# A graph-network layer: the logarithms of the second part, 512 columns each, joined into one of 1024

### What is the reference?

```python
def ssp(x):
    return jax.nn.softplus(x) - LN2
...
    xi = ssp(xa @ W_i + b_i)
    xj_feat = ssp(xa @ W_j + b_j)
    pxj = g * xj_feat[idx_j]
    xj = jax.ops.segment_sum(pxj, idx_i, num_segments=n_atoms)
    m = xi + xj
    for l in range(W_res1.shape[0]):
        y = ssp(m)
        m = m + (ssp(y @ W_res1[l] + b_res1[l]) @ W_res2[l] + b_res2[l])
    m = ssp(m)
    return u * x + (m @ W_out + b_out)
...
    x = _layernorm(x + _L0_gnn_ref(...), axis=-1)
```

### What was edited?

The two logarithms of a half pair become one instruction of 1024 columns. It waits until both exponentials are complete and increments its semaphore once. VectorE still guards 512 columns at a time, and both of its guards wait for the one logarithm. TensorE's program is untouched.

```diff
@@ ScalarE, softplus @@
                 one = expb[:, s - 2:s - 1] if s > 2 and short else 1.0
-                for h in range(2):
-                    act.wait_ge(s_exp, 2 * n + h + 1)
-                    nc.scalar.activation(t[:, q, h * HALF:(h + 1) * HALF], e[:, q, h * HALF:(h + 1) * HALF],
-                                         ACT.Ln, bias=one).then_inc(s_log, 1)
+                act.wait_ge(s_exp, 2 * n + 2)
+                nc.scalar.activation(t[:, q, :], e[:, q, :], ACT.Ln, bias=one).then_inc(s_log, 1)
@@ VectorE, softplus, both branches @@
-                        dve.wait_ge(s_log, 2 * n + h + 1)
+                        dve.wait_ge(s_log, n + 1)
```

### What does the profiler show before the change?

How to read it: one execution, slowest core, us unless ns; L and a number is a source line. 1 busy time by engine, 2 the same in 40 slices (tenths; PEclk the granted TensorE clock), 3 DMA queues, 4 the chain that set the end, 5 groups by cost and what they waited for, 6 DMA issues and landing times.

```text
span 2422.8 us, 40512 instructions
## 1 busy us (share of the span) xinstructions
PE 2031.6 (84%) x9092; PEld 1235.6 (51%) x9187; DVE 1712.8 (71%) x4297; ACT 2011.3 (83%) x3726; POOL 1771.1 (73%) x1931
## 2 busy tenths in 40 slices
PE   2338888888878769999999999999999999999995
PEld 1337778888877634444444444444444444444442
DVE  2236676666766547777777788877777777777885
ACT  1236777777776569999999999999999999999995
POOL 3027777777777648888888788888888888888876
PEclk8679998899998889999999999999999999999998
DMA  9988787777887733333333333333333333333331
GB/s 341 425 333 210 207 215 208 205 196 209 213 210 196 178 110 131 128 128 128 127 138 133 135 139 137 132 139 139 139 139 139 135 130 127 128 126 133 139 130 61
DMA packets 160414, 406.44 MB, mean 168 GB/s; under 512 B 43848, under 2 KB 71246, under 8 KB 155790
## 3 DMA queue, kind: packets, MB, share of 16 engines
q1 hardware_dynamic: 125902, 380.55, 43.6%
q0 software_dynamic: 34496, 25.72, 7.8%
HBM read 238.69 MB, written 167.51 MB: 168 GB/s over the span
## 4 chain that ended last, share of the span: by engine, by line
ACT 36%; PE 19%; issue 7%; DVE 2%; POOL 1%; ACTq 1%; POOLq 0%; DVEq 0%
ACT e L637 19%; ACT t L642 17%; PE ps L1033 8%; PE ps L1042 7%; PE ps L1022 4%; DVE uf L816 1%; ACTq L635 1%; POOL z L506 0%; POOL xj_nat L485 0%; POOL rstd L495 0%; POOL message_sums L459 0%; DVE z L841 0%; DVE stats L850 0%; DVE mv L859 0%; POOLq L76 0%
## 5 line engine op out<-in xcount | busy, mean ns | idle before, releaser
L1033 PE MATMUL ps<-ug,w 128*128 128x512 f32 x2352 | 1160.5, 616 | 96.2 <-DVE ug L816 96.1
L816 DVE SCALAR_TENSOR_TENSOR ug<-t,ps 128x512 f32<-128x512 f32 x1176 | 763.7, 686 | 239.6 <-ACT t L642 220.1
L637 ACT ACTIVATE e<-ps 128x512 f32<-128x512 f32 x1372 | 796.7, 658 | 67.5 <-PE ps L1022 36.6
L642 ACT ACTIVATE t<-e,expb 128x512 f32<-128x512 f32 x1176 | 813.0, 772 | 0.0
L1033 PEld LDWEIGHTS ps<-ug,w 128*128 128x128 f32 x2352 | 393.7, 189 | 793.1 <-DVE ug L816 643.5
L459 POOL DMA_INDIRECT message_sums<-comb,rows x196 | 314.8, 1606 | 196.9 <-issue 139.0
L485 POOL TENSOR_TENSOR xj_nat<-xj_nat,xi_nat 128x1024 f32<-128x1024 f32 x98 | 231.8, 2366 | 255.1 <-DMA xi_nat<-atom_layer_results 249.8
L506 POOL TENSOR_SCALAR z<-z,rstd,shift 128x128 f32<-128x128 f32 x784 | 338.1, 448 | 20.8 <-POOL shift L501 20.8
L567 ACT ACTIVATE e<-ps 128x512 f32<-128x512 f32 x196 | 117.6, 600 | 241.1 <-PE ps L928 174.7
L729 DVE SCALAR_TENSOR_TENSOR z<-t,ps 128x512 f32<-128x512 f32 x196 | 134.5, 686 | 205.7 <-ACT t L574 154.4
L437 POOL DMA_INDIRECT xe<-in_x_dram,dst_now x196 | 194.9, 994 | 87.4 <-issue 44.7
(11 more groups left out here) (96 smaller groups left out, 2232.1 us busy)
## 6 DMA issues: line engine op xcount, KB each, us to landing
x_nat<-in_x_dram SPq DMA_DIRECT2D x196, 512.0 KB
message_sums<-start_rows SPq DMA_DIRECT2D x36, 1408.0 KB
atom_layer_results<-z SPq DMA_DIRECT2D x98, 512.0 KB
xi_nat<-atom_layer_results SPq DMA_DIRECT2D x98, 512.0 KB, 4.5
xj_nat<-message_sums SPq DMA_DIRECT2D x98, 512.0 KB, 3.5
out_dram<-z SPq DMA_DIRECT2D x98, 512.0 KB, 2.6
srow<-in_src_dram SPq DMA_DIRECT2D x48, 256.0 KB
attr<-in_edge_attr_dram SPq DMA_DIRECT2D x48, 128.0 KB
```

Source lines behind the costliest of these rows:

```text
L637: nc.scalar.activation(e[:, q, h * HALF:(h + 1) * HALF], ps[:, lo + h, :], ACT.Exp, **kw).then_inc(s_exp, 1)
L642: nc.scalar.activation(t[:, q, h * HALF:(h + 1) * HALF], e[:, q, h * HALF:(h + 1) * HALF], ACT.Ln, bias=one).then_inc(s_log, 1)
L816: nc.vector.scalar_tensor_tensor(out=target[:, q, half], in0=t[:, q, half], scalar=CAP, in1=ps[:, lo + h, :], op0=ALU.min, op1=ALU.max).th ...
L1033: nc.tensor.matmul(ps[:, lo + h, :], w, ug[:, q, h * HALF:(h + 1) * HALF], start=bool(s % 2), stop=True, skip_group_check=not s % 2).then_ ...
```

### What were the times without the change?

| | before |
|---|---|
| time, median of 3 | 2415.85 us |
| span of the profiled execution | 2422.8 us |
| ScalarE busy | 2011.3 us (83%) |
| TensorE busy | 2031.6 us (84%) |
| VectorE busy | 1712.8 us (71%) |
| GpSimd busy | 1771.1 us (73%) |

### What happened to the run time?

The kernel now needs 2.9% more time.

The kernel with the joined logarithm takes 2485.49 us, median of four runs (2483.39 to 2487.28), against 2416.33 us before: a ratio of 1.029, with a 95% interval of 1.0275 to 1.0304. It is slower by 69 us. The range held it, but it is about half of the 132 us that were forecast.

What follows compares the result with a forecast made beforehand. It took the dependence loop of one q to bound the kernel: about 4.75 us with the join against 4.37 for two steps, 0.19 to 0.2 us a step over 686 steps, about 130 us more: 2548 us, between 2470 and 2620.

Steps and rivals of the forecast that it cites:

- The range: Whole kernel: 2548 us predicted, between 2470 and 2620, with chance 0.88 for slower by over 0.2%.
- some 0.35 us of slack: Before the change: products end at 1507.64, the second half's exponential of that q is due near 1508.0.
- the size of the loop: One q, second exponential round to itself: about 4.75 us with the join, 2.38 a step, against 4.37 for two steps.
- a saving of 0.14 us for one instruction less: ScalarE, each step: exponentials start every 0.475 us, logarithms every 0.615; the joined one pays the difference once.
- the wait on the second exponential: ScalarE, each step: the logarithm needs it complete, 0.66 us after its start rather than 0.475; 0.2 to 0.25 given back.
- near 2.2: ScalarE's own work in a half-pair step after the join, claimed to stay at about this many us.
- The strongest way to the other side: Larger slack, loop doesn't bind, 0.14 us saved at each of 686 steps: 2320 us; chance of faster by over 0.2%: 0.07.
- The change of pair: At s = 2, output products and sums with x may add some; TensorE's shorter transposes may return some; no size given.

### Why was the prediction right, and which term was too large?

A half pair is 1024 columns in two halves of 512. In each of its steps ScalarE takes two exponentials and the logarithm, VectorE guards the two halves (minimum and maximum), and TensorE multiplies both; q names the two half pairs that take turns. A pair goes through 14 such steps.

**The main cause** of the 69 us is that the first guard of a half pair now waits for the logarithm of all 1024 columns and so starts 0.57 us later. In the steps within a pair this makes a loop of dependences longer than ScalarE's own work, and there about half of the time is lost; the other half is lost at the change from one pair to the next, where the loop meets TensorE's full stretch (see below). In the loop the joined logarithm ends, the first guard follows, then both products in TensorE's fixed order, then the second exponential of the same q, and then again the logarithm. The chain of waits measures 4.57 us for this loop, 2.285 a step, against 2.18 to 2.19 a step before, when ScalarE set the pace. With the join kept and only the first guard cut to half its columns in 10 of 14 steps, the kernel took 1.0018 of the time of before in place of 1.029; with the second guard cut instead it took 1.0295. So it isn't VectorE's amount of work, and ScalarE's wait, which both of these keep, doesn't make the loss by itself. With two logarithms kept and both guards merely told to wait for the second, it took 1.0327.

**Where the extra loop time comes from.** Before, a first guard began when the first logarithm ended, about 1.24 us after the second exponential began (about 1503.66, which is 0.475 after the first at 1503.18, to 1504.90). With the join it begins 1.81 us after (1502.41 to 1504.22). That is 0.57 us more in each turn. The prediction had read some 0.35 us of slack between the products' end and the exponential that needs them; 0.57 less that slack leaves about 0.2 us a turn or 0.1 a step, which is what the chain shows. This step of the prediction, the loop, its direction and the slack, held.

**What failed: the size of the loop.** The prediction summed it to about 4.75 us, 2.38 a step, and so 130 us. Measured against it:

| term of the sum | predicted, us | chain after, us |
|---|---|---|
| second exponential | 0.66 | 0.61 |
| hand-over to the logarithm | 0.06 | 0.02 |
| joined logarithm | 1.15 to 1.25 | 1.16 |
| hand-over to the guard | none | 0.02 |
| first guard | 0.69 | 0.70 |
| hand-over to TensorE | 0.06 | 0.04 |
| both products | 1.99 | 2.00 |
| hand-over to the exponential | 0.06 | 0.02 |
| one turn | about 4.75 | 4.57 |

The mechanism was right and some terms were too large. As written they add up to 4.67 to 4.77, so "about 4.75" needs 1.23 us for the joined logarithm, which took 1.16: this is 0.07 of the 0.18 too much, and the middle of the terms, 4.72, would have given about 120 us in place of 130. The exponential's 0.66 was the mean of the page before, where its records in the second part run from 0.58 to 0.76 us; after the change they run from 0.58 to 0.60, and why they were longer before is not shown. The hand-overs were all taken at 0.06, though those into and out of ScalarE are 0.02. Together it is only 4% of the loop. But what counts is the excess over two ScalarE steps, 4.37 us: 0.38 was predicted and 0.20 measured, about half.

The prediction multiplied this excess by all 686 steps. With the measured 0.10 a step that gives 69 us, the measured slowdown, but in part by chance: within a pair nine of the 14 steps lose 0.08 us each, and the five around the change of pair, for which the prediction had no number, lose 0.15 each.

**ScalarE's side.** The prediction put a saving of 0.14 us for one instruction less against 0.2 to 0.25 for the wait on the second exponential, which by itself would make a step of 2.24 to 2.29 us, and said "near 2.2". With that wait added alone to the two logarithms, ScalarE's step grew from 2.18 to 2.33 us (ratio 1.0348): the wait is 0.15. The joined logarithm releases ScalarE after 1.05 us where two took 1.24: the saving is 0.19. ScalarE's own step is thus 2.15 us: the wait was put too high and the saving too low. The strongest way to the other side, 2320 us, supposed that the loop had enough slack and that only the saving of one instruction counted; the slack was not enough. Even with the loop shortened the time only came back to that of before.

**The change of pair** was left as "may add some, may return some". It adds. This table is worked out from the starts of first guards in the timelines of one pair, in us:

| | before | joined | two logarithms, both guards wait for the second | joined, first guard halved |
|---|---|---|---|---|
| a whole pair, 14 steps | 31.23 (1520.24 to 1551.47) | 32.72 (1510.95 to 1543.67) | 32.89 (1499.98 to 1532.87) | 31.39 (1502.36 to 1533.75) |
| five steps around the change of pair | 11.51 | 12.27 | 12.26 | 12.00 |
| the nine steps that follow | 19.72, 2.19 each | 20.45, 2.27 each | 20.63, 2.29 each | 19.39, 2.15 each |

Half of the loss lies around the change of pair, where the output products of the previous pair fill TensorE. These rows are the end of that stretch, before and then after:

```profile
1530.51 0.60 ACT L637 ACTIVATE e<-ps 128x512 f32<-128x512 f32 x1 [0.52 <-PE ps L1033]
1531.01 1.32 ACT L642 ACTIVATE t<-e,expb 128x512 f32<-128x512 f32 x2
1531.75 1.30 DVE L816 SCALAR_TENSOR_TENSOR ug<-t,ps 128x512 f32<-128x512 f32 x2 [0.55 <-ACT t L642]
```

```profile
1521.40 0.60 ACT L637 ACTIVATE e<-ps 128x512 f32<-128x512 f32 x1 [0.52 <-PE ps L1031]
...
1522.04 1.15 ACT L641 ACTIVATE t<-e,expb 128x1024 f32<-128x1024 f32 x1
...
1523.22 1.28 DVE L814 SCALAR_TENSOR_TENSOR ug<-t,ps 128x512 f32<-128x512 f32 x2 [0.81 <-ACT t L641]
```

From the exponential that TensorE releases to the first guard it is 1.24 us before and 1.82 after. The stretch of TensorE's work ahead of it, from the first transposes (1520.99 and 1511.69) to that exponential, grew from 9.52 to 9.71 us; the chain of waits puts this at the first products of the stretch, the second of which waits for its guard. The two differences, 0.58 and 0.19, make the 0.76 but for rounding. The 0.58 is the same late guard, met once a pair without slack, and with two logarithms and both guards late the five steps take 12.26 us too. The 49 pairs at 1.49 us more make 73 us, against 69 measured.

With the join and the first guard halved, the same three marks, the first guard of a pair, the one after the change and the first of the next pair, are

```profile
1502.36 1.28 DVE L815 SCALAR_TENSOR_TENSOR uf<-t,ps 128x512 f32<-128x512 f32 x2 [1.13 <-ACT t L641]
...
1514.36 1.02 DVE L815 SCALAR_TENSOR_TENSOR ug<-t,ps 128x256 f32<-128x256 f32 x2 [1.07 <-ACT t L641]
...
1533.75 1.28 DVE L815 SCALAR_TENSOR_TENSOR uf<-t,ps 128x512 f32<-128x512 f32 x2 [1.14 <-ACT t L641]
```

So that kernel's 1.0018 is a balance: its five steps around the change of pair still lose 0.49 us, and its nine others gain 0.33, since the loop no longer binds there and ScalarE's step with the joined logarithm is the shorter one, 2.15 us.

### What carries over to other kernels?

Joining instructions saves a fixed cost on their own engine, but the first consumer then waits for the last column. Write down the loop from the join back to itself and compare it with the pace of the engine that sets the time. Do the same for a stretch in which another engine is full, since a late start may be paid there in full. When the loop is only just longer, the loss is the small difference of two large sums, so take each term from a record of an instruction that waited alone, and each hand-over from the same two engines.

### What did the runs show of the hardware?

ScalarE's time to finish and its time until it takes the next instruction differ. An exponential of 512 columns takes 0.60 us when it has waited, yet in a queue the next starts after 0.475. The joined logarithm of 1024 columns takes 1.15 us and frees the engine after 1.05. So a dependence between neighbours on ScalarE, the logarithm on the exponential just ahead of it, costs 0.15 us that independent neighbours don't pay, although nothing else runs in between.

The Trainium skill, "ScalarE: Activation LUTs", section "Rules for kernel authors", budgets about 0.3 us for an activation with a per-partition bias plus 0.83 ns per element. That would be an estimate of 1.15 us for 1024 columns. The trace agrees: the 588 joined logarithms with that bias have a mean of 1148 ns.

The joined logarithm with the constant bias of 1 at s = 2 has a duration of 1.06 us, against 1.15 with `expb`, which is a column read from a tile:

```profile
1514.34 1.06 ACT L641 ACTIVATE t<-e 128x1024 f32<-128x1024 f32 x1
```
